# Making y and v on both row tiles, with y brought across by two SBUF to SBUF DMAs

## The diff under test

`y` of a group (but the first) is made for 192 m on each half of the partitions: the lower output partitions hold m 0 to 191, the upper ones 192 to 383, and each is made in two parts of 96, one by each row tile. Two DMAs issued by SyncE copy each half to the other half of the partitions, so the two halves of the partitions hold the group's m in opposite order, and the scores read their weights from the place that follows from it. `v` of tiles 0 and 1 is made by the lower row tile, that of tile 2 by the upper one. The results of one row tile stand in one half of the ring slot. VectorE adds the bias to 192 columns of `y` in place of 384. The semaphores `y_full` and `v_full` become `row0_full` and `row1_full`, and both are waited for. The first group is made as before on one row tile, in four parts.

```diff
+V_AT, V_STEP, Y_AT = 192, 192, 256
+    OWN = GM // 2
-        y = sb("y", [P, 2, G, P])
+        y = sb("y", [P, 2, GM])
@@ sync
+            def copy_y(t):
+                parity = t % 2
+                sp.wait_ge(yv_read, 2 * t + 1)
+                for h in range(2):
+                    own, other = slice(h * C, (h + 1) * C), slice((1 - h) * C, (2 - h) * C)
+                    sp.dma_start(y[other, parity, OWN:GM], y[own, parity, 0:OWN]).then_inc(y_copied[parity], 16)
             def turn(t):
+                if t < TG - 1 and t != SWAP - 1:
+                    copy_y(t + 1)
                 if t + 2 < TG:
-                    sp.wait_ge(v_full, t + 1)
-                    sp.wait_ge(y_full, t + 1)
+                    sp.wait_ge(row0_full, t + 1)
+                    sp.wait_ge(row1_full, t + 1)
                     load_group((t + 2) // GROUPS, t + 2, t % 2)
                 if t == SWAP - 1:
                     for n in range(NCH + 1):
                         if n:
                             sp.wait_ge(bn_taken, NCH + n)
                         load_stage(n)
+                        if n == PREPARE + 1:
+                            copy_y(t + 1)
                 if t == SWAP:
                     for n in range(NCH + 1, 2 * NCH):
                         sp.wait_ge(g_ready, n - 1)
                         load_stage(n)
@@ tensor, scores
+                    if t and j == 0:
+                        pe.wait_ge(y_copied[t % 2], 32 * ((t + 1) // 2))
...
+                        m0 = (b * P + half * C + r * OWN) % GM
                         last = nc.tensor.matmul(
                             ring[half * C:(half + 1) * C, b, r * HALF:(r + 1) * HALF],
-                            y[rows, t % 2, b, half * C:(half + 1) * C], g[rows, j, :], start=True, stop=True)
+                            y[rows, t % 2, m0:m0 + C], g[rows, j, :], start=True, stop=True)
@@ tensor, make_yv of every group but the first
-                for b in range(G):
-                    for half in range(2):
-                        m0 = b * P + half * C
-                        last_v = nc.tensor.matmul(ring[half * C:(half + 1) * C, 0, b * C:(b + 1) * C],
-                                                  lower[:, m0:m0 + C], WX_T[0:C, :], start=True, stop=True)
-                        if b == 0:
-                            last_y = nc.tensor.matmul(ring[half * C:(half + 1) * C, 0, HALF:HALF + GM],
-                                                      A_T[C:P, :], upper, start=True, stop=True)
+                for b in (0, 2, 1):
+                    r = b // 2
+                    rows = slice(r * C, (r + 1) * C)
+                    for half in range(2):
+                        m0 = b * P + half * C
+                        last = nc.tensor.matmul(
+                            ring[half * C:(half + 1) * C, 0, V_AT + b * V_STEP:V_AT + b * V_STEP + C],
+                            x_group[rows, parity, m0:m0 + C], WX_T[rows, :], start=True, stop=True)
+                last_of_row = [None, None]
+                for half in range(2):
+                    for r in range(2):
+                        rows = slice(r * C, (r + 1) * C)
+                        m0 = half * OWN + r * OWN // 2
+                        at = r * HALF + Y_AT
+                        last_of_row[r] = nc.tensor.matmul(
+                            ring[half * C:(half + 1) * C, 0, at:at + OWN // 2],
+                            A_T[rows, :], x_group[rows, parity, m0:m0 + OWN // 2], start=True, stop=True)
+                last_of_row[0].then_inc(row0_full, 1)
+                last_of_row[1].then_inc(row1_full, 1)
@@ vector, take_yv
-                nc.vector.tensor_scalar(y[:, parity, :, :].rearrange("p b m -> p (b m)"), ring[:, 0, HALF:HALF + GM],
-                                        y_b, None, ALU.add).then_inc(yv_read, 1)
+                    y_made = ring[:, 0, :].rearrange("p (r n) -> p r n", r=2)[:, :, Y_AT:Y_AT + OWN // 2]
+                    v_parts = ring[:, 0, V_AT:V_AT + G * V_STEP].rearrange("p (b c) -> p b c", b=G)[:, :, 0:C]
+                    nc.vector.tensor_scalar(y[:, parity, 0:OWN].rearrange("p (r n) -> p r n", r=2), y_made,
+                                            y_b, None, ALU.add).then_inc(yv_read, 1)
```

More of the change, by code:

```diff
@@ L124, in attention_kernel @@
         group_ready = sem("group_ready")
-        y_full = sem("y_full")
-        v_full = sem("v_full")
+        row0_full = sem("row0_full")
+        row1_full = sem("row1_full")
         yv_read = sem("yv_read")
+        y_copied = [sem(f"y_copied{k}") for k in range(2)]
         scores_made = sem("scores_made")
@@ L286, in second_products, with make_first_yv @@
                 last.then_inc(z_done, 1)
[L288 to L295, removed]
+            def make_first_yv():
+                pe.wait_ge(group0_ready, 1)
+                lower, upper = x_group[0:C, 0, :], x_group[C:P, 0, :]
                 for b in range(G):
@@ L300, in make_yv @@
                                                   lower[:, m0:m0 + C], WX_T[0:C, :], start=True, stop=True)
-                        if b == 0:
-                            last_y = nc.tensor.matmul(ring[half * C:(half + 1) * C, 0, HALF:HALF + GM],
-                                                      A_T[C:P, :], upper, start=True, stop=True)
-                last_y.then_inc(y_full, 1)
-                last_v.then_inc(v_full, 1)
+                for half in range(2):
+                    for part in range(2):
+                        m0 = (half + part) % 2 * OWN
+                        at = HALF + part * OWN
+                        last_y = nc.tensor.matmul(ring[half * C:(half + 1) * C, 0, at:at + OWN],
+                                                  A_T[C:P, :], upper[:, m0:m0 + OWN], start=True, stop=True)
+                last_v.then_inc(row0_full, 1)
+                last_y.then_inc(row1_full, 1)
+            def make_yv(t):
+                parity = t % 2
+                pe.wait_ge(group_ready, t)
+                for b in (0, 2, 1):
[7 more added lines that the diff above has]
+                last_of_row = [None, None]
+                for half in range(2):
+                    for r in range(2):
[7 more added lines that the diff above has]
+                last_of_row[1].then_inc(row1_full, 1)
             def mean_over_group(stat, slot):
@@ L320, in _ @@
             pe.wait_ge(weights_made, 1)
-            make_yv(0)
+            make_first_yv()
             def turn(t):
@@ L418, in take_yv @@
                 parity = (t + 1) % 2
-                dve.wait_ge(y_full, t + 2)
-                nc.vector.tensor_scalar(y[:, parity, :, :].rearrange("p b m -> p (b m)"), ring[:, 0, HALF:HALF + GM],
-                                        y_b, None, ALU.add).then_inc(yv_read, 1)
-                dve.wait_ge(v_full, t + 2)
+                dve.wait_ge(row0_full, t + 2)
+                dve.wait_ge(row1_full, t + 2)
+                if t < 0:
+                    y_made = ring[:, 0, HALF:HALF + GM]
+                    v_parts = ring[:, 0, 0:G * C].rearrange("p (b c) -> p b c", b=G)
+                    nc.vector.tensor_scalar(y[:, 0, :], y_made, y_b, None, ALU.add).then_inc(yv_read, 1)
+                else:
+                    y_made = ring[:, 0, :].rearrange("p (r n) -> p r n", r=2)[:, :, Y_AT:Y_AT + OWN // 2]
+                    v_parts = ring[:, 0, V_AT:V_AT + G * V_STEP].rearrange("p (b c) -> p b c", b=G)[:, :, 0:C]
+                    nc.vector.tensor_scalar(y[:, parity, 0:OWN].rearrange("p (r n) -> p r n", r=2), y_made,
+                                            y_b, None, ALU.add).then_inc(yv_read, 1)
                 if t > 0:
                     dve.wait_ge(v_made, len(V_PIECES) * t)
-                nc.vector.tensor_tensor(v[:, parity, :, :], ring[:, 0, 0:G * C].rearrange("p (b c) -> p b c", b=G),
+                nc.vector.tensor_tensor(v[:, parity, :, :], v_parts,
                                         v_bias.unsqueeze(1).to_broadcast([P, G, C]), ALU.add).then_inc(yv_read, 1)
```

## The computation

```python
# x: (2, 64, 96, 96); N = 9216 positions per image, C = 64 channels
h = group_norm(x, 32 groups)
xt = conv1x1(h, theta_w, theta_b)            # (B, N, C)
yp = conv1x1(h, phi_w, phi_b)                # (B, C, N)
scores = einsum('bnc,bcm->bnm', xt, yp)
attn = softmax(scores, axis=1)               # over n, for each m
z = einsum('bnm,bmc->bnc', attn, xt)
out = x + conv1x1(z, W_w, W_b)
```

## Where the time went without the edit

| | |
|---|---|
| time, median of 3 runs | 2329.66 us (2329.46 to 2329.78) |
| the profiled execution's own time | 2330.18 us |
| its span, granted clock | 2328.4 us, 0.998 |
| PE busy | 2289.2 us (98%), 21520 matmul records |
| DVE busy | 1916.6 us (82%) |
| ACT busy | 1485.8 us (64%) |
| POOL busy | 275.3 us (12%) |
| chain that ended last | PE 93%, issue 4%, DVE 1%, POOL 1%, ACT 1% |
| y: PE MATMUL L302, 64x384 out, x192 | 42.4 us busy, mean 515 ns |
| v: PE MATMUL L299, 64x64 out, x576 | 27.8 us busy, mean 228 ns |
| y: DVE TENSOR_SCALAR L420, x48 | 29.6 us, mean 617 ns |
| v: DVE TENSOR_TENSOR L425, x48 | 16.7 us, mean 347 ns |
| idle before PE MATMUL L256 | 5.9 us, POOL v_scaled L551 |

### Its profile

The page is one execution under the profiler, slowest core; times in us unless marked ns, Lnnn a source line. Parts: engine busy times, 40 slices in busy tenths (PEclk is TensorE's granted clock), DMA queues, the critical chain, the costliest instruction groups (busy, mean ns, idle before and its releaser), DMA issues.

```text
span 2328.4 us, 49421 instructions
## 1 busy us (share of the span) xinstructions
PE 2289.2 (98%) x21520; PEld 1409.4 (61%) x21520; DVE 1916.6 (82%) x2166; ACT 1485.8 (64%) x2642; POOL 275.3 (12%) x214
## 2 busy tenths in 40 slices
PE   5999999999999999999899999999999999999999
PEld 1466666666666666666456666666666666666664
DVE  6888888888888888889878888888888888888884
ACT  4666666666666666666656666666666666666662
POOL 3100011000100010001310001000100011000100
PEclk9999999999999999999999999999999999999999
DMA  2000000000000000001130000000000000000001
GB/s 58 5 5 5 8 5 5 5 8 5 5 5 8 5 5 5 5 13 45 41 83 7 8 5 5 5 8 5 5 5 5 8 5 5 5 8 5 1 1 42
DMA packets 16425, 26.95 MB, mean 12 GB/s; under 512 B 3104, under 2 KB 9264, under 8 KB 16208
## 3 DMA queue, kind: packets, MB, share of 16 engines
q1 hardware_dynamic: 15504, 22.43, 3.7%
q10 hardware_dynamic: 624, 1.18, 0.2%
q0 software_dynamic: 80, 0.18, 0.0%
HBM read 19.06 MB, written 4.72 MB: 10 GB/s over the span
## 4 chain that ended last, share of the span: by engine, by line
PE 93%; issue 4%; DVE 1%; POOL 1%; ACT 1%; DMA 0%; SPq 0%; POOLq 0%; ACTq 0%
PE ring L247 45%; PE zbank L256 45%; PE ring L256 1%; PE ring L299 1%; DVE neg_max L443 1%; POOL g L529 1%; PE ring L302 1%; ACT probs L367 1%; DMA acc<-x 0%; POOL v_scaled L551 0%; DVE bn L483 0%; PE ring L308 0%; DVE y L420 0%; SPq L167 0%; DVE acc L435 0%
## 5 line engine op out<-in xcount | busy, mean ns | idle before, releaser
L367 ACT ACTIVATE probs<-ring,neg_max 128x1024 f32<-128x1024 f32 x1296 | 1433.7, 1111 | 804.7 <-DVE neg_max L443 804.7
L443 DVE TENSOR_REDUCE neg_max<-ring 128x1 f32<-128x1024 f32 x1296 | 1510.6, 1218 | 77.1 <-PE ring L247 75.5
L247 PE MATMUL ring<-g,y 64*64 64x512 f32 x10368 | 1304.8, 591 | 7.6 <-ACT probs L367 4.5
L256 PE MATMUL zbank<-probs,v_scaled 64*64 64x512 f32 x10128 | 1293.2, 590 | 5.9 <-POOL v_scaled L551 5.9
L247 PEld LDWEIGHTS ring<-g,y 64*64 64x64 f32 x10368 | 694.5, 133 | 439.3 <-issue 221.8
L256 PEld LDWEIGHTS zbank<-probs,v_scaled 64*64 64x64 f32 x10128 | 693.3, 133 | 389.2 <-issue 214.9
L438 DVE TENSOR_TENSOR acc<-zbank,acc 128x512 f32<-128x512 f32 x413 | 285.6, 691 | 281.7 <-PE zbank L256 279.4
L551 POOL TENSOR_TENSOR v_scaled<-v,factor 128x192 f32<-128x192 f32 x144 | 161.8, 1152 | 1967.9 <-DVE factor L468 1967.9
L367 ACT ACTIVATION_READ_ACCUMULATOR probs<-ring,neg_max 128x1 f32 x1296 | 252.4, 195 | 0.0
L529 POOL TENSOR_SCALAR x_group<-x_group,mean,rstd 128x384 f32<-128x384 f32 x47 | 77.4, 1646 | 6.7 <-DVE rstd L414 6.7
L299 PEld LDWEIGHTS ring<-made_weights,x_group 64*64 64x64 f32 x576 | 21.2, 135 | 46.8 <-ACT probs L367 43.6
(11 more groups left out here) (47 smaller groups left out, 100.1 us busy)
## 6 DMA issues: line engine op xcount, KB each, us to landing
x_group<-x SPq DMA_DIRECT2D x96, 96.0 KB, 2.5
stage<-x SPq DMA_DIRECT2D x36, 128.0 KB, 2.7
out<-acc SPq DMA_DIRECT2D x36, 128.0 KB, 2.3
acc<-x SPq DMA_DIRECT2D x18, 128.0 KB, 2.7
acc<-x SPq DMA_DIRECT2D x3, 384.0 KB, 10.1
acc<-x ACTq DMA_DIRECT2D x3, 384.0 KB, 8.6
v_scaled<-narrow_weights POOLq DMA_DIRECT2D x1, 112.2 KB, 6.5
wide_sb<-wide_weights POOLq DMA_DIRECT2D x1, 64.5 KB, 8.0
```

Source lines behind the costliest of these rows:

```text
L247: last = nc.tensor.matmul(ring[half * C:(half + 1) * C, b, r * HALF:(r + 1) * HALF], y[rows, t % 2, b, half * C:(half + 1) * C], g[rows, j ...
L256: last = nc.tensor.matmul(z_place(c)[h * C:(h + 1) * C, :], v_scaled[rows, group % 2, j, b, :], probs[rows, c % SLOTS, b, h * HALF:(h + 1) ...
L367: nc.scalar.activation(probs[:, (NCH * t + j) % SLOTS, b, :], ring[:, b, :], ACT.Exp, bias=neg_max[:, t % 2, k:k + 1], accum_out=chunk_sum ...
L443: nc.vector.tensor_reduce(neg_max[:, t % 2, k:k + 1], ring[:, k % RING, :], AX.X, ALU.max, negate=True).then_inc(max_taken, 1)
```

## Timing with the edit

The kernel needs nearly the same time, 0.36% more.

The changed kernel took 2337.6 us, median of 7 runs (2336.43 to 2338.36), against 2329.46 us for the kernel before in the same comparison. The ratio is 1.0036 with a 95% interval of 1.0025 to 1.0048: slower by 0.36%. The profiled execution took 2337.54 us, span 2335.7 us, granted clock 0.995.

What follows compares the result with a forecast made beforehand. The prediction took TensorE as the bound, busy for 98% of the span. It summed 2329.7 - 8 (steady part) + 16.5 (swap to the second image) = 2338 us, range 2330 to 2346.

Steps and rivals of the forecast that it cites:

- its two terms: Steady part: about 8 us gained over 47 groups; swap to the second image: 16.5 us added to the stall.
- the gain: Preparation of y and v in each group: 0.18 us returned per group, about 8 us in all.
- the loss: Turn of the swap: the stage loads wait behind the new copy, adding 16.5 us to TensorE's stall.
- short steps: Chain of stage loads: starts 17.9 us later, perhaps 15.5 where each step takes its shortest 5.3 us.
- the wait for ScalarE unchanged: Preparation in each group: wait for the first probs, about 0.25 us, stays; with four more records, 0.18 us is returned.
- off the path: VectorE's shorter addition of y in each group: claimed not to affect the time.
- one stretch of turn 23: Old preparation stretches one block from 2.57 to 3.22 us: 0.65 us per group, about 0.25 of it waiting for probs.
- strongest way to the other side: Uneven row tiles cost more than the stretched block shows; evening returns 0.45 us per group, 21 us, giving 2325 us.
- The slow block behind the stall: TensorE's block after the swap's stall, 5.39 instead of 3.05 us: already paid before the change, nothing more added.

## Looking back

### Why the prediction was right

The predicted 2338 us lies 0.4 us from the measured 2337.6, and its two terms were the two that the traces show. That it came so close is partly luck: the gain was counted at 8 us and measured 10.1, the loss was counted at 16.5 and measured 17.4 to 18.1, and the two misses partly offset each other. The place and the cause of the loss were foreseen. The way in which the gain arises was not.

**The main cause: one wait in front of a chain of loads.** The kernel works in 48 turns, one for each group of 384 positions. Turn 23 brings in the second image: eight times, SyncE loads a piece into the one buffer `stage`, and GpSimd normalises it, some 5.5 us a step. SyncE works its program in order, and the change put "wait until VectorE has added this group's `y`, then copy" ahead of these loads. The Trainium skill says so of the mechanism ("DMA: Bandwidth & Descriptors", in the part on the anatomy of one DMA): DMA engines do not wait on semaphores, any wait happens on the issuing sequencer before dispatch. The traces agree: the first load behind the wait went out at 1130.52, 2.45 us after the first copy, and GpSimd had sat idle for 22.07 us. GpSimd then reaches `v_scaled` only behind the chain, and TensorE waited 24.16 us for it where it had waited 5.91. Moved behind one of the loads, the same copies made the kernel 2318.93 us, 10.0 us less than the kernel before, where the change had made it 8.1 us more: 18.1 us by the place of the wait. And the wait alone, put into the kernel before without any copy, made it 2345.36 us, 16.5 us more than the kernel before. That settles the cause from both sides.

**The size of the loss.** The prediction took the start of the chain as 17.9 us later, allowed for short steps, and counted 16.5. Relative to the start of turn 23 (its first weight load), `v_scaled` came 17.8 us later (63.2 us before, 81.0 after), since the chain took 45.4 us, 0.2 more than before. Counted from the start of turn 24 that is 18.0, as turn 23 had become 0.2 shorter. Turn 24 itself grew by 17.4; the other 0.6 came back in the slow blocks behind the stall (below). The term was 0.9 us small, because the short steps were hoped for and did not come. A chain measured in the same kernel is best taken at its measured length.

**The steady gain.** A turn has nine chunks; in each, TensorE makes scores (from `g` and `y`) and second products (from `probs` and `v_scaled`). In chunk 5 it also makes `y` and `v` of the next group, the preparation. Its matmuls run in the lower and the upper row tile, the two halves of TensorE's rows, side by side. The prediction argued that the preparation costs what its busier row tile costs, 0.64 us before and 0.37 after, held the wait for ScalarE unchanged, and counted 0.18 us per group, 8 us. Measured: 0.22 us a turn, 9.7 us, and 0.4 at the start. The times below are means over turns 27 to 45. A chunk is counted from its first scores matmul to that of the next, and all other chunks take 5.15 us. "Ahead" is the time from the first second product of chunk 5 to the first matmul of the preparation, "preparation" from there to the next second product.

| placement of v and y | busier row tile, columns x 0.86/512 us | ahead, us | preparation, us | chunk 5, us | chunk 1, us | turn, us |
|---|---|---|---|---|---|---|
| v below, y of 384 above (before) | 0.64 | 1.29 | 0.40 | 5.98 | 5.24 | 47.27 |
| evened, y still 384 | 0.48 | 1.13 | 0.54 | 5.97 | 5.15 | 47.17 |
| the change (copies ahead of the loads or behind) | 0.38 (0.37 in the prediction) | 1.17 | 0.39 | 5.85 | 5.15 | 47.05 |
| v below, y of 192 above | 0.32 | 1.13 | 0.38 | 5.80 | 5.15 | 47.00 |

The turn follows the busier tile, in the last three rows almost exactly: 0.16 us of row tile gives 0.17 of turn, the last 0.05 gives 0.05. From the first row to the second 0.16 gives only 0.10. Making VectorE's addition of `y` as long as before left the turn at 47.00, so none of it is VectorE's: the prediction's "off the path" holds, although the weight loads of the next scores seem to wait for it.

**The step that was read wrongly.** The prediction took the whole cost of the old preparation from one stretch of turn 23, second products to next scores, 3.22 us in place of 2.57, and put it down to the busier tile. After the change the same stretch is still 3.21 us:

```profile
1125.70 1.04 PE L276 MATMUL zbank<-probs,v_scaled 64*64 64x512 f32 x8
...
1128.91 2.80 PE L267 MATMUL ring<-g,y 64*64 64x512 f32 x24
```

By that stretch there would have been no gain. An ordinary turn shows another. Before:

```profile
1470.77 1.24 PE L256 MATMUL zbank<-probs,v_scaled 64*64 64x512 f32 x8
1472.06 0.27 PE L299 MATMUL ring<-made_weights,x_group 64*64 64x64 f32 x1
...
1474.17 3.05 PE L247 MATMUL ring<-g,y 64*64 64x512 f32 x24
```

After:

```profile
1481.71 1.09 PE L276 MATMUL zbank<-probs,v_scaled 64*64 64x512 f32 x8
1482.88 0.39 PE L336 MATMUL ring<-made_weights,x_group 64*64 64x64 f32 x10
...
1484.98 2.80 PE L267 MATMUL ring<-g,y 64*64 64x512 f32 x24
```

The stretch takes 3.40 us before and 3.27 after. Of the 0.13 us, 0.12 lie ahead of the preparation, where TensorE waits for ScalarE's first `probs`, and 0.01 in the preparation itself. Another 0.09 us of the gain stands in chunk 1, at a second wait for ScalarE (below). So 0.21 of the 0.22 us are shorter waits for ScalarE, which the prediction held unchanged. The stretch of turn 23 could have said so: without the 0.25 us of wait it holds 0.40 us, not the 0.64 that 384 columns take.

The reason is that a block's first matmul is one of the row tile that is ahead. TensorE of the kernel before, at the start of a steady turn:

```profile
1444.93 3.05 PE L256 MATMUL zbank<-probs,v_scaled 64*64 64x512 f32 x24
1447.51 3.05 PE L247 MATMUL ring<-g,y 64*64 64x512 f32 x24
1450.17 2.96 PE L256 MATMUL zbank<-probs,v_scaled 64*64 64x512 f32 x24
```

So one tile trails, and the scores of both must stand before VectorE and ScalarE can go on. The trail is paid at two waits for ScalarE. In chunk 1 the first costs 0.09 us of pitch (2.66 instead of 2.57), and the trail falls from 0.30 to 0.21: the weight load that waits there comes at the very start of its matmul, 1.75 us into the block, and in the changed kernel 1.55 us in, 0.17 ahead of its matmul:

```profile
1449.26 0.41 PEld L247 LDWEIGHTS ring<-g,y 64*64 64x64 f32 x8 [0.45 <-ACT probs L367]
```

```profile
1460.08 0.37 PEld L267 LDWEIGHTS ring<-g,y 64*64 64x64 f32 x8 [0.49 <-ACT probs L411]
```

In chunk 5 the second makes the preparation start late: 1.29 us after the second products with a trail of 0.21, 1.17 with 0.06, 1.13 with 0.02. In turn 23 there was no trail at that place, and it is 1.11 in all of these kernels. So the strongest way to the other side that the prediction named, that the uneven tiles cost more than the stretch shows, was right in kind; it gave 0.04 us a turn beyond the forecast, not the 0.27 that would have turned the result.

**The slow block behind the stall.** The prediction counted nothing more for it. Stretches of the block after the stall, with TensorE's busy time and, third from the end, the granted clock. Before:

```profile
1163.75:1168.90 5.15, 5.15 (x24) 1.53 (x28) 0.00 (x0) 0.00 (x0) 4.44 (x3) 0.50 0.00 0
```

After:

```profile
1176.51:1181.45 4.94, 4.94 (x24) 1.54 (x28) 0.00 (x0) 0.00 (x0) 4.44 (x3) 0.52 0.00 0
```

The block ran at a granted clock of 0.50, the level of 1.2 GHz, after a stall of 5.9 us, and at 0.52 after one of 24.2 us, and took 5.2 and 4.9 us in place of 2.57. In the kernel before, the low level also reached into the next block, which took 2.96 us (1168.92 to 1171.88); in the changed kernel it took 2.58. A stall four times as long bought no slower block: the two blocks gave 0.6 us back. "TensorE: Matmul & The Clock Gate" of the Trainium skill (Part 1, what's actually happening) knows two levels only, half and full; the rows agree, where a value between is the mean of a stretch that holds both.

### What to carry to other kernels

A new wait in a queue that works in order delays all that stands behind it: before putting it there, look at every turn that queues something else, above all the rare one (a swap, a first or last turn), and place the wait in a gap of what it would hold up. Here one such place cost 18.1 us, almost twice the gain of 9.7 us that 44 turns brought together. When matmuls are packed on row tiles, count the columns of the busier tile, and measure the cost over a whole ordinary turn: the stretch where the work stands shows the tile that is ahead, and what the other is late by is paid at a later wait. And test the parts alone: here the halves without the new placement of `v` were the shortest, 2315.79 us.

### What the runs showed of the hardware beyond what was expected

An imbalance of the row tiles outlives the work that made it. In the kernel before, one tile trailed the other through the rest of the turn and into the next, rows of 3.05 and 2.96 us against 2.80, until both tiles had to wait for the same thing. In an ordinary turn that is the wait for ScalarE ahead of the next preparation, where the first matmuls of both tiles (L299 below, L302 above) start together at 1472.06. TensorE of the kernel before in turn 23:

```profile
1100.44 3.05 PE L247 MATMUL ring<-g,y 64*64 64x512 f32 x24
...
1104.66 0.38 PE L308 MATMUL ring<-half_stat,wide_sb 128*128 128x1 f32 x2 [0.31 <-ACT probs L367]
...
1106.74 2.75 PE L247 MATMUL ring<-g,y 64*64 64x512 f32 x24
```

Behind a single 128x128 matmul the row is 2.75 us where it was 3.05, and the second pair of records starts 0.01 us behind the first where it was 0.30. The Trainium skill has both sides of it ("TensorEngine Tiling (Array Packing)", Key Properties): tiles operate independently, and a change of the tiling mode drains the engine. The trace agrees with the first, by the 0.30 us of trail. It does not isolate the second, since ahead of this matmul the engine also waited 0.31 us for ScalarE, which may have been enough.

The block after a stall is not equally slow each time. With the wait alone added to the kernel before, the 24 records of that block took 4.17 us at a mean clock of 0.65, against 5.39 us at 0.50 in the kernel before without it, after stalls of 22.4 and 5.9 us:

```profile
1180.49:1184.49 4.00, 4.00 (x24) 1.32 (x28) 0.00 (x0) 0.00 (x0) 4.00 (x3) 0.65 0.00 0
```

That run came 1.6 us under its forecast of 2347 us. Of this, 0.6 is the kernel before, 2328.91 us beside it and not the 2329.5 that the forecast started from; the 1.2 us of the block would cover the rest, but one trace of each kernel doesn't show how the block spreads over executions.
